# Last expert's up products in two halves of its tokens, between the down products of the last two experts

**Profile.** How to read it: one execution, slowest core, us unless ns; L and a number is a source line. 1 busy time by engine, 2 the same in 40 slices (tenths; PEclk the granted TensorE clock), 3 DMA queues, 4 the chain that set the end, 5 groups by cost and what they waited for, 6 DMA issues and landing times. The chain is left out here.

```text
span 448.0 us, 14988 instructions
## 1 busy us (share of the span) xinstructions
PE 421.7 (94%) x5628; PEld 293.7 (66%) x5628; DVE 293.0 (65%) x878; ACT 300.2 (67%) x537; POOL 310.1 (69%) x495
## 2 busy tenths in 40 slices
PE   7899999999999999999999999999998957899991
PEld 4665667665767676666667675767664543699991
DVE  7475576766686868576767674775768652476751
ACT  5978586868786868787777777776748432555540
POOL 4546475868787878687878777787677875066663
PEclk8999999999999999999999999999999976999997
DMA  8663602101110211021212201212021032994110
GB/s 246 226 204 114 209 15 75 37 19 46 31 56 20 60 51 32 26 73 38 60 39 67 68 13 38 62 37 78 21 81 37 25 101 75 336 358 138 34 43 28
DMA packets 33023, 37.15 MB, mean 83 GB/s; under 512 B 3650, under 2 KB 29255, under 8 KB 32952
## 3 DMA queue, kind: packets, MB, share of 16 engines
q1 hardware_dynamic: 29448, 27.43, 20.0%
q0 software_dynamic: 3072, 8.37, 5.1%
q10 hardware_dynamic: 432, 0.40, 0.3%
HBM read 15.69 MB, written 16.91 MB: 73 GB/s over the span
## 5 line engine op out<-in xcount | busy, mean ns | idle before, releaser
L1074 DVE COPY_PREDICATED own<-before,turns 128x1024 f32<-128x1024 uint32 x56 | 68.8, 1229 | 41.7 <-PE turns L458 41.7
L1555 POOL TENSOR_TENSOR OL<-O,OH 128x512 fp32r<-128x512 f32 x64 | 81.7, 1283 | 17.3 <-ACT OH L829 17.2
L816 ACT ACTIVATE PR<-own 128x1024 f32<-128x1024 f32 x64 | 65.4, 1022 | 15.6 <-DVE own L1074 15.6
L1546 POOL TENSOR_SCALAR_AFFINE_SELECT PM<-PR 128x1024 f32<-128x1024 f32 x64 | 70.2, 1098 | 7.2 <-ACT PR L822 7.1
L822 ACT ACTIVATE PR<-PR 128x1024 f32<-128x1024 f32 x64 | 67.2, 1050 | 0.1
L454 PE MATMUL own<-Q,K 64*32 64x128 f32 (+3 forms) x896 | 58.7, 441 | 2.8 <-issue 1.4
L458 PE MATMUL turns<-Q,K 64*32 64x128 f32 (+3 forms) x896 | 57.4, 429 | 0.0
L1107 DVE TENSOR_TENSOR O<-turns,R 128x512 f32<-128x512 f32 x64 | 43.0, 682 | 18.3 <-PE turns L497 18.2
L1591 POOL DMA_INDIRECT sorted_rows<-PAY,slot_i x32 | 34.7, 1083 | 13.4 <-issue 12.4
L458 PEld LDWEIGHTS turns<-Q,K 64*32 64x32 f32 x896 | 36.6, 107 | 9.5
L802 ACT ACTIVATE Q<-turns 128x512 f32<-128x512 f32 x64 | 38.3, 600 | 6.3 <-PE turns L380 5.1
(11 more groups left out here) (201 smaller groups left out, 1038.0 us busy)
## 6 DMA issues: line engine op xcount, KB each, us to landing
sorted_rows<-empty_row SPq DMA_DIRECT2D x8, 776.0 KB, 6.3
VM<-V SPq DMA_DIRECT2D x56, 64.0 KB, 2.1
out_dram<-PAY SPq DMA_DIRECT2D x32, 64.0 KB, 1.8
w_stage<-w_dram SPq DMA_DIRECT2D x8, 256.0 KB
PR<-sorted_rows SPq DMA_DIRECT2D x2, 776.0 KB, 9.1
x_sb<-sorted_rows SPq DMA_DIRECT2D x2, 776.0 KB, 10.3
x_sb<-x_dram SPq DMA_DIRECT2D x3, 512.0 KB, 5.8
O<-w_dram SPq DMA_DIRECT2D x4, 256.0 KB, 8.4
```

The source lines that it names most:

```text
L816: act.activation(pr, own[:, :, :].rearrange("p a n -> p (a n)"), ACT.Tanh, scale=SCORE_SCALE).then_inc(tanhed, 1)
L1074: dve.copy_predicated(own[:, :, :].rearrange("p a (r n) -> p (a r) n", n=P), before[:, :].bitcast(U32).unsqueeze(1).to_broadcast([P, 2 * R ...
L1546: pool.affine_select(out=PM[:, u % P_RING, :].rearrange("p (r n) -> p r n", n=P), in_=PR[:, u % P_RING, :].rearrange("p (r n) -> p r n", n ...
L1555: pool.tensor_tensor(OL[:, t % 2, :, half], O[:, t % 2, :, half], OH[:, t % 2, :, half].bitcast(F32), ALU.subtract).then_inc(ol_done, 1)
```

**Old kernel.**

| what | before |
|---|---|
| time, median of 3 | 449.98 us (448.69 to 450.17) |
| profiled execution: time, span | 449.76 us, 448.0 us |
| busy over the span: PE, DVE, ACT, POOL | 421.7, 293.0, 300.2, 310.1 us |
| 390 to 435 us: PE busy | without a gap |
| one relu of 128x512 on ACT | 0.69 us |
| VectorE's two operations on a down tile | 0.29 us each |
| granted TensorE clock 390 to 440 us | 1.00 |

**Computes.**

```python
def _layernorm(x, axis=-1, eps=1e-05): ...

def _moe_forward(x, Wg, W1, b1, W2, b2):          # 4096 tokens of 128, 8 experts of 512 places
    ...
    expert_in = jnp.einsum('tec,th->ech', dispatch, tokens)
    hidden = jax.nn.relu(jnp.einsum('ech,ehf->ecf', expert_in, W1) + b1[:, None, :])
    expert_out = jnp.einsum('ecf,efh->ech', hidden, W2) + b2[:, None, :]
    out = jnp.einsum('tec,ech->th', combine, expert_out)
    return out.reshape(B, S, H)
...
    h = _layernorm(x, axis=-1) * (1 + ca) + sa
    x = x + ga * _L0_attn_ref(h, L0_attn_Wq, L0_attn_Wk, L0_attn_Wv, L0_attn_Wo)
    h = _layernorm(x, axis=-1) * (1 + cb) + sb
    x = x + gb * _L0_ffn_ref(h, L0_ffn_Wg, L0_ffn_W1, L0_ffn_b1, L0_ffn_W2, L0_ffn_b2)
    return x
```

**Change tried.** The up chunks of the last expert (7) are each made in two halves of 256 tokens, first half of all four chunks, then the second; their relus are halved in the same way. The down tiles of expert 6 start one place earlier, directly behind the last down tile of expert 5, and the first two down tiles of expert 7, which read only the first half of the tokens, are set between the up halves of the second half. The last two down tiles of expert 7 stand at the end. The third of them in the sequence waits for the relus chunk by chunk. VectorE's and GpSimd's programs stay as they are.

```diff
--- before.py
+++ after.py
@@ -725,6 +725,15 @@
                     pe.wait_ge(relu_done, FC * (e - 1) + f + 1)
                 three_passes(up_banks[f], w1H[:, e % 2, w], w1L[:, e % 2, w], xTH[:, e % 2, :], xTL[:, e % 2, :]).then_inc(up_done, 1)
 
+            def up_half(h, f):
+
+                e, w, at = EXPERTS - 1, slice(f * P, (f + 1) * P), slice(h * BT, (h + 1) * BT)
+                if h == 0 and f == 0:
+                    pe.wait_ge(xTL_kept, e + 1)
+                    pe.wait_ge(w1L_kept, e + 1)
+                pe.wait_ge(relu_done, FC * (e - 1 + h) + f + 1)
+                three_passes(up_banks[f][:, at], w1H[:, e % 2, w], w1L[:, e % 2, w], xTH[:, e % 2, at], xTL[:, e % 2, at]).then_inc(up_done, 1)
+
             def down(e, s):
                 n = ST * e + s
                 if s == 0:
@@ -733,6 +742,8 @@
                 if n >= 2:
                     pe.wait_ge(g_scaled, n - 1)
                 for f in range(FC):
+                    if e == EXPERTS - 1 and s == ST // 2:
+                        pe.wait_ge(relu_done, FC * (e + 1) + f + 1)
                     last = pe.matmul(down_banks[s % 2][:, 0:P], hidden[e % 2][:, f, s * P:(s + 1) * P], w2_sb[e][:, f, :],
                                      start=(f == 0), stop=(f == FC - 1))
                 last.then_inc(down_done, 1)
@@ -742,19 +753,33 @@
             run_idle(1, 2)
             for f in range(FC):
                 up(0, f)
-            for e in range(1, EXPERTS):
+            for e in range(1, EXPERTS - 1):
                 up(e, 0)
                 down(e - 1, 0)
                 up(e, 1)
                 down(e - 1, 1)
                 up(e, 2)
-                if e < EXPERTS - 1:
-                    turn_rows(e + 1)
+                turn_rows(e + 1)
                 down(e - 1, 2)
                 up(e, 3)
                 down(e - 1, 3)
-            for s in range(ST):
-                down(EXPERTS - 1, s)
+
+            down(EXPERTS - 2, 0)
+            up_half(0, 0)
+            down(EXPERTS - 2, 1)
+            up_half(0, 1)
+            down(EXPERTS - 2, 2)
+            up_half(0, 2)
+            up_half(0, 3)
+            down(EXPERTS - 2, 3)
+            up_half(1, 0)
+            down(EXPERTS - 1, 0)
+            up_half(1, 1)
+            down(EXPERTS - 1, 1)
+            up_half(1, 2)
+            up_half(1, 3)
+            down(EXPERTS - 1, 2)
+            down(EXPERTS - 1, 3)
 
         def program_act(act):
             def split_high(i):
@@ -1023,6 +1048,13 @@
                 act.wait_ge(up_done, FC * e + f + 1)
                 act.activation(hidden[e % 2][:, f, :], up_banks[f], ACT.Relu, bias=b1_col[:, e, f:f + 1]).then_inc(relu_done, 1)
 
+            def relu_half(h, f):
+                e, at = EXPERTS - 1, slice(h * BT, (h + 1) * BT)
+                if h == 0 and f == 0:
+                    act.wait_ge(down_done, ST * (e - 1))
+                act.wait_ge(up_done, FC * (e + h) + f + 1)
+                act.activation(hidden[e % 2][:, f, at], up_banks[f][:, at], ACT.Relu, bias=b1_col[:, e, f:f + 1]).then_inc(relu_done, 1)
+
             act.wait_ge(w1_in, 16 * EXPERTS)
             act.wait_ge(rest_in, 32)
             act.wait_ge(masked, 2 * TILES)
@@ -1032,15 +1064,16 @@
             high_rows(1)
             for f in range(FC):
                 relu(0, f)
-            for e in range(1, EXPERTS):
+            for e in range(1, EXPERTS - 1):
                 relu(e, 0)
-                if e < EXPERTS - 1:
-                    split_w1(e + 1)
+                split_w1(e + 1)
                 relu(e, 1)
                 relu(e, 2)
-                if e < EXPERTS - 1:
-                    high_rows(e + 1)
+                high_rows(e + 1)
                 relu(e, 3)
+            for h in range(2):
+                for f in range(FC):
+                    relu_half(h, f)
 
         def program_dve(dve):
             def split_low(i):
```

**Predicted.** TensorE was taken to bound the expert stage until its last products, and GpSimd's scatters the end behind them. The last scatter's gain of 0.66 us, with all behind it unchanged, gave 449.98 - 0.66 = 449.3 us, range 448.3 to 450.3.

**Effect.** The kernel needs nearly the same time, 0.23% less.

| | before | after |
|---|---|---|
| time, median of 22 | 450.11 us (448.45 to 450.86) | 449.22 us (447.96 to 450.74) |
| ratio after/before | | 0.9977, 95% interval 0.9967 to 0.9987 |
| profiled execution: time, span | 449.76, 448.0 us | 448.10, 446.4 us |
| busy: PE, DVE, ACT, POOL | 421.7, 293.0, 300.2, 310.1 us | 422.7, 293.0, 301.3, 310.2 us |

The kernel became faster by 0.23%, 1.0 us, and the interval reaches from 0.13% to 0.33% (0.6 to 1.5 us); the two medians lie 0.9 us apart. No engine is less busy; TensorE and ScalarE are busy 1 us longer each.

The account below looks back on a forecast made before the run.

Parts of the forecast that it names:

- What bounds the end: Last two experts: TensorE bounds until its last products, then GpSimd, four steps of 1.28 us against tiles every 0.89 us.
- The cost of the halves: Last expert's up work on TensorE: 256-column passes at 0.11 to 0.12 us, so eight halves cost about four whole products.
- The rival for a slower kernel: TensorE's up halves: each costs a whole product, adding 2.8 us, time 451.7 us; chance of slower 0.06.
- The new waits: TensorE, expert 7's third down tile and expert 6's first: waits for relus, 0.3 us together, last addition ends near 439.6.
- The floor at GpSimd: Last eight scatters: first fixed by GpSimd's previous work and VectorE's preparation; at best 431.89 + 7 x 1.28 = 440.85, replacing 441.51.
- What of the change brings it: Tiles' arrival at GpSimd: expert 6's tiles and expert 7's first two come earlier; gain 0.66 us.
- The size: Whole kernel: 449.3 us, 0.66 us or 0.15% less; chance 0.77 for within 0.3%.

**Why the prediction was right.**

**What bounds the end: right.** It said that TensorE bounds the expert stage, but that GpSimd's scatters, which can't follow tiles that come every 0.89 us, bound what lies behind it. The main cause of the measured outcome is this: in the kernel before, GpSimd first idled between expert 6's tiles (up to 1.60 us from scatter to scatter) and then had a queue of the last expert's four, and with the change it scatters all eight tiles one every 1.28 us, 0.97 of work and 0.30 between, so its last scatter starts 0.70 us earlier (14.06 instead of 14.76 us, counted from the start of expert 6's last up chunk, up to which nothing was changed). That TensorE is not what the change relieved is shown from both sides. VectorE's last addition starts 0.24 us later with the change. And in the kernel before, 0.89 us more of TensorE work on the very last tile left the last scatter where it was (14.75), while leaving out the scatter of the last expert's first tile, with TensorE's work unchanged, brought it to 14.14.

**The cost of the halves: right.** It priced eight half chunks as four whole ones, from passes of 256 columns that followed each other at 0.11 to 0.12 us in the attention stage. In the changed kernel such a pass takes 0.12 us of TensorE's time and a whole one 0.23; the eight halves took 8 x 0.36 = 2.88 us and the four whole chunks 4 x 0.70 = 2.80. The rival for a slower kernel, a half as dear as a whole, did not come about.

**The new waits: right as a sum, not in its parts.** It allowed 0.3 us for two added waits for relus, of expert 6's first tile and of the last expert's third, and put the end of VectorE's last addition at 439.6 us, 12.85 us after the start of expert 6's last up chunk; it was 12.53 + 0.29 = 12.82. The first wait came: expert 5's last down tile and expert 6's first took 0.16 us more than 2 x 0.89, and with expert 6's tiles in their old place the last addition started 0.12 us earlier. The other added next to nothing. With the last expert in halves and expert 6's tiles in their old place, its last two down tiles took 0.19 us more than their products, but in the kernel before, expert 6's last tile and the last expert's first two already took 0.17 more than theirs. The rest of the 0.24 us by which the last addition moved fits the 0.08 us that the halves cost more.

**The floor at GpSimd: right, with one reason too many.** It held expert 6's first scatter fixed and set seven steps of 1.28 us behind it, which gave a gain of 0.66 us; the trace has 0.70. It gave two reasons why the first scatter can't move. What held it is VectorE: the scatter started 0.79 us after the end of the addition that stood behind expert 7's preparation (1.4 us on VectorE). That is the delay seen at the other places where GpSimd waited for a tile, and GpSimd had been idle for 0.47 us. GpSimd's own previous scatter ended at 430.45, and with 0.30 us between two scatters it would have let it start at 430.75 instead of 430.92, so it was 0.17 us from being the reason. That previous scatter had itself taken 1.38 us instead of 0.97; it ran beside VectorE's preparation.

**What of the change brings it: told too broadly.** It counted expert 6's earlier tiles among what is gained. With expert 6's down tiles left in their old place and only the halves in, the last scatter started at 14.06 us as well; with the earlier place and whole chunks at 14.88, no gain, with a ratio of 1.001 (0.9999 to 1.002). The earlier place bought nothing, since VectorE's preparation stood in the way of the first tile anyway. The times of whole kernels can't tell this by themselves: with the halves alone the ratio was 0.9989 (0.9976 to 1.0002), with the whole change 0.9977 (0.9967 to 0.9987). The halves are what matters: the last expert's first two tiles need only half of its tokens, so they can be made while up work is still left to set between them.

**The size: right within what can be measured.** The forecast of 449.3 us stands beside 449.22, and in that the closeness is partly luck: it took 0.66 us off 449.98, the median of three executions, while the median of 22 is 450.11, from which the same 0.66 gives 449.45. The change in time was 1.0 us (ratio 0.9977, interval 0.9967 to 0.9987), the forecast 0.66, the traces 0.70; both lie in the interval of 0.6 to 1.5 us. Whether the rest of 0.3 us is more than noise is left open: expert 6's last up chunk started anywhere from 425.4 to 428.3 us in the eight traces taken, in kernels that do the same up to there. The forecast could not price what follows the last scatter's start; it stayed the same within the 0.1 us to which a span is given, 6.49 us before and 6.55 after.

**Why not more.** The changed kernel has used up its room. Call a tile ready 0.79 us after the end of VectorE's addition to it. The last tile but one is then ready 0.07 us ahead of its turn at GpSimd, and the last one 0.45 us. With that one scatter left out the last one starts only 0.06 us earlier in the changed kernel (0.62 before), and 0.89 us more of TensorE now cost 0.46 us (nothing before). Shorter products on TensorE alone would meet a train of scatters that has no gap from expert 6's first tile on. So to go on, both GpSimd's scatters and TensorE's last products would have to be shortened; this is worked out from the room, and no run tried it.

The Trainium skill, in "GPSIMD Engine Reference", section "When to use GPSIMD", says that data-dependent scatter is GpSimd's alone, and that a pair of its cores makes the descriptors of a DMA issued through it. The trace agrees in that every scatter keeps GpSimd busy, the last eight for 0.97 us each per 128 rows of 512 bytes; what it does in that time the trace doesn't show. The Trainium skill's "DMA: Bandwidth & Descriptors", section "Anatomy of one DMA — SWDGE (gpsimd) path", calls the share of descriptor generation in one DMA's fixed cost small and variable. No run here separates that share. But a small share of one DMA is not yet a small cost for a train of them: GpSimd's 0.97 us and the 0.30 us behind it recur with every scatter, and they set the end of this kernel.

**What to carry to other kernels.**

Where a slow engine delivers the results one by one at the end, look at its starts and not at its busy share: if it idles between early pieces and has a queue at the end, the time lies in the order in which pieces reach it, and the floor is its first piece that can't move, plus the number of steps behind it times its step. Halving the last stage's input pays if it lets the first results be finished while other work is left to fill between them, and if the half passes cost half. And read how much room each piece has ahead of its turn after the change; where it is near zero for two engines at once, relieving one alone brings next to nothing (0.06 us here, for one scatter less).

**What the runs showed of the hardware.**

- An indirect scatter of 128 rows of 512 bytes took GpSimd 0.96 to 0.99 us in 25 of the 32 scatters of the expert stage, in the trace of the kernel before. The other seven took 1.37 to 1.38 us, and they are the seven that ran beside the addition over 128x512 in VectorE's preparation of an expert; whether that made them longer wasn't tested. If the next one's data are there, it starts 0.30 us later; if GpSimd has been waiting for them, it starts 0.79 us after VectorE's addition ends. Half a microsecond of the path from VectorE to a scatter is thus hidden only when GpSimd is busy.
- A relu of 128x256 took ScalarE 0.47 us (0.84 for two back to back) where one of 128x512 took 0.69, so two halves cost more than a whole, while TensorE's passes halved with the columns (0.12 and 0.23 us). ScalarE had the idle time for it.
